# Second cross-attention of a two-layer kernel, regrouped: four groups of four heads in place of four tiles of tokens

## What was changed

Stage C is grouped by heads instead of tokens. Four heads lie in 32 rows of the queries, so a group's scores come from four products of 32 rows and 128 columns, one for each token tile, and the groups are interleaved. Four groups have a bank each. The sums of the exponentials are taken on VectorE, and GpSimd multiplies the exponentials by the reciprocals before they are transposed. When all four groups are transposed, four products of 512 columns, with the values (32 columns of weights) as the stationary side, write the output already transposed, each into 32 partitions of one bank. One evacuation, four output products and one residual follow. The key block shrinks to a quarter, and `head_in` is a new constant of it. The diff by engines, in the order GpSimd, ScalarE, VectorE, TensorE (indentation cut by eight):

```diff
-VW = H0 * HD1 + H0
-PV, OT, OUT = slice(0, NG1 * VW), slice(144, 272), slice(272, 400)
+VW = H0 * HD1
...
 key1 = sb("key1", [P, P])
-kblk1 = sb("kblk1", [P, NB, H1, KEYS])
+head_in = sb("head_in", [P, H0])
+kblk1 = sb("kblk1", [P, NB, H0, KEYS])
...
-max1, inv1 = (sb(n, [P, 2, H1]) for n in ("max1", "inv1"))
+max1, sum1, inv1 = (sb(n, [P, 2, NJ * H0]) for n in ("max1", "sum1", "inv1"))
...
-pt1 = sb("pt1", [P, 2, SEQ])
-o1, ot1 = (sb(n, [P, 2, P]) for n in ("o1", "ot1"))
+pt1 = sb("pt1", [P, NG1, SEQ])
+ot1 = sb("ot1", [P, SEQ])
...
-tile_bank = [5, 6, 7, 1]
+group_bank = [5, 6, 7, 1]
+PV, OUT1 = 5, 6
...
-        for b in range(NB):
-            last = nc.gpsimd.tensor_tensor(kblk1[:, b], spread(key1[:, b * KEYS:(b + 1) * KEYS], 1, H1),
-                                           spread(C["head16"], 2, KEYS), ALU.mult)
-        last.then_inc(sem["kblk1_ready"], 1)
+        nc.gpsimd.tensor_tensor(kblk1[:], spread(key1[:].rearrange("p (b k) -> p b k", b=NB), 2, H0),
+                                spread(spread(head_in[:], 1, NB), 3, KEYS), ALU.mult).then_inc(
...
+        def probs1(*groups):
+            if c is None:
+                return
+            for g in groups:
+                pool.wait_ge(sem["inv_ready1"], NG1 * c + g + 1)
+                nc.gpsimd.tensor_tensor(heads(ex1[:, g % 2], NJ * H0), heads(ex1[:, g % 2], NJ * H0),
+                                        spread(inv1[:, g % 2], 2, KEYS), ALU.mult).then_inc(sem["probs_ready1"], 1)
...
             nc.gpsimd.tensor_copy(row[:, d % 2, :, 2 * D].bitcast(U32), C["place"][:, d * NJ:(d + 1) * NJ]).then_inc(
                 sem["rows_kept"], 1)
+        probs1(0, 1)
         if a is not None:
             pool.wait_ge(sem["inv_ready0"], a + 1)
             nc.gpsimd.tensor_tensor(heads(pn0[:], NJ * H0), heads(ex0[:], NJ * H0), spread(inv0[:], 2, KEYS),
                                     ALU.mult).then_inc(sem["probs_ready0"], 1)
             if a == 0:
                 prepare_values1()
+        probs1(2)
+        spare(0, 1, 2, 3, 8, 9)
+        probs1(3)
+        if a is not None:
             rstd_of(SB, a, "B")
             if a + 1 < NB:
                 rstd_of(SA, a + 1, "A")
-        spare(0, 1, 2, 3, 8, 9)
         if d is not None:
...
-        def exp1(j):
+        def exp1(g):
             if CC:
-                act.wait_ge(sem["shift_ready1"], NJ * c + j + 1)
-                nc.scalar.activation(ex1[:, j % 2], sh1[:, j % 2], ACT.Exp, scale=HD1 ** -0.5).then_inc(
+                act.wait_ge(sem["shift_ready1"], NG1 * c + g + 1)
+                nc.scalar.activation(ex1[:, g % 2], sh1[:, g % 2], ACT.Exp, scale=HD1 ** -0.5).then_inc(
                     sem["exp_ready1"], 1)
-        def probs_t1(j):
+        def probs_t1(g):
             if CC:
-                evacuate(pt1[:, j % 2], bank[tile_bank[j]][:], "pt_psum1", NJ * c + j + 1, "pt_ready1")
-        def out_t1(j):
+                evacuate(pt1[:, g], bank[group_bank[g]][:], "pt_psum1", NG1 * c + g + 1, "pt_ready1")
+        def out_t1():
             if CC:
-                evacuate(ot1[:, j % 2], bank[tile_bank[j]][:, OT], "ot_psum1", NJ * c + j + 1, "ot_ready1")
+                evacuate(ot1[:], bank[PV][:], "pv_psum1", c + 1, "ot_ready1")
...
         exp1(3)
         if A:
             evacuate(pt0[:], bank[0][:], "pt_psum0", a + 1, "pt_ready0")
-        out_t1(0)
         probs_t1(2)
         hidden(6)
         spare(5)
-        out_t1(1)
         probs_t1(3)
         hidden(7)
         spare(6)
-        out_t1(2)
+        out_t1()
         spare(7)
         if A:
             evacuate(xt_b[:, a % 2], bank[0][:], "xt_psum_B", a + 1, "xt_ready_B")
-        out_t1(3)
         if B:
...
-        def softmax1(j):
+        def softmax1(g):
             if not CC:
                 return
-            s = heads(bank[tile_bank[j]][:], H1)
-            dve.wait_ge(sem["scores_psum1"], NJ * c + j + 1)
-            link(reduce(max1[:, j % 2], s, ALU.max), "C")
-            if j >= 2:
-                dve.wait_ge(sem["exp_ready1"], NJ * c + j - 1)
-            tt(heads(sh1[:, j % 2], H1), s, spread(max1[:, j % 2], 2, KEYS), ALU.subtract).then_inc(
+            s = heads(bank[group_bank[g]][:], NJ * H0)
+            dve.wait_ge(sem["scores_psum1"], NG1 * c + g + 1)
+            link(reduce(max1[:, g % 2], s, ALU.max), "C")
+            if g >= 2:
+                dve.wait_ge(sem["exp_ready1"], NG1 * c + g - 1)
+            tt(heads(sh1[:, g % 2], NJ * H0), s, spread(max1[:, g % 2], 2, KEYS), ALU.subtract).then_inc(
                 sem["shift_ready1"], 1)
-        def normalise1(j):
+        def sums1(g):
             if not CC:
                 return
-            pv = bank[tile_bank[j]][:, PV].rearrange("p (c v) -> p c v", c=NG1)
-            dve.wait_ge(sem["pv_psum1"], NJ * c + j + 1)
-            link(nc.vector.reciprocal(inv1[:, j % 2].rearrange("p (c h) -> p c h", c=NG1),
-                                      pv[:, :, H0 * HD1:VW]), "C")
-            tt(o1[:, j % 2].rearrange("p (c h d) -> p c h d", c=NG1, h=H0),
-               pv[:, :, 0:H0 * HD1].rearrange("p c (h d) -> p c h d", h=H0),
-               spread(inv1[:, j % 2].rearrange("p (c h) -> p c h", c=NG1), 3, HD1), ALU.mult).then_inc(
-                   sem["o_ready1"], 1)
-        def residual1(j):
+            dve.wait_ge(sem["exp_ready1"], NG1 * c + g + 1)
+            link(reduce(sum1[:, g % 2], heads(ex1[:, g % 2], NJ * H0), ALU.add), "C")
+            nc.vector.reciprocal(inv1[:, g % 2], sum1[:, g % 2]).then_inc(sem["inv_ready1"], 1)
+        def residual1():
             if not CC:
                 return
-            if j == 0:
-                dve.wait_ge(sem["xcb_ready"], c + 1)
-                if c >= 2:
-                    dve.wait_ge(sem["rows_kept"], c - 1)
-            dve.wait_ge(sem["out_psum1"], NJ * c + j + 1)
-            tt(xd[:, c % 2, j], xcb[:, j], bank[tile_bank[j]][:, OUT], ALU.add).then_inc(sem["x_ready1"], 1)
...
             tt(heads(sh0[:], NJ * H0), scores, spread(max0[:], 2, KEYS), ALU.subtract).then_inc(
                 sem["shift_ready0"], 1)
+        sums1(0)
+        sums1(1)
+        if A:
             if first:
                 prepare_values1()
             dve.wait_ge(sem["exp_ready0"], a + 1)
...
         softmax1(2)
         spare(4)
-        normalise1(0)
         softmax1(3)
-        normalise1(1)
+        sums1(2)
         spare(5)
         if A:
             dve.wait_ge(sem["out_psum0"], a + 1)
@@ -846,26 +853,22 @@
                 sem["xb_ready"], 1)
             dve.wait_ge(sem["xb_ready"], a + 1)
             norm_stats(SB, a, "B", 1.0, LN_EPS, xb[:, a % 2])
-            if a + 1 < NB:
-                norm_stats_a(a + 1)
-        residual1(0)
+        sums1(3)
+        if A and a + 1 < NB:
+            norm_stats_a(a + 1)
         if CC and DD and d % GB == GB - 1:
             slot_starts()
             slot_experts()
             slot_rows(d // GB)
-        normalise1(2)
         spare(6)
         if A:
             norm_apply(SB, a, "B", xn_b, xb[:, a % 2])
-        residual1(1)
-        normalise1(3)
         spare(7)
         if A and a + 1 < NB:
             norm_apply(SA, a + 1, "A", xn_a, xa[:, a + 1])
-        residual1(2)
         if A:
             argmax0()
-        residual1(3)
+        residual1()
         if B:
...
-        def scores1(j):
+        def scores1(*groups):
             if not CC:
                 return
-            if j == 0:
+            if 0 in groups:
                 pe.wait_ge(sem["q1_ready"], c + 1)
-            if j == 3 and DD:
+            if 3 in groups and DD:
                 pe.wait_ge(sem["ranks_read"], d + 1)
-            mm(bank[tile_bank[j]][:], q1[:, cols(j)], flat(kblk1[:, c])).then_inc(sem["scores_psum1"], 1)
-        def probs_t1(j):
+            for j in range(NJ):
+                for g in groups:
+                    own = slice(g * P // NG1, (g + 1) * P // NG1)
+                    last = mm(bank[group_bank[g]][:, cols(j)], q1[own, cols(j)], flat(kblk1[own, c]))
+                    if j == NJ - 1:
+                        last.then_inc(sem["scores_psum1"], 1)
+        def probs_t1(g):
             if CC:
-                pe.wait_ge(sem["exp_ready1"], NJ * c + j + 1)
-                transposes(bank[tile_bank[j]], ex1[:, j % 2], NG1, "pt_psum1")
-        def values1(j):
+                pe.wait_ge(sem["probs_ready1"], NG1 * c + g + 1)
+                transposes(bank[group_bank[g]], ex1[:, g % 2], NJ, "pt_psum1")
+        def values1():
             if not CC:
                 return
-            pe.wait_ge(sem["pt_ready1"], NJ * c + j + 1)
+            pe.wait_ge(sem["pt_ready1"], NG1 * (c + 1))
             for g in range(NG1):
-                last = mm(bank[tile_bank[j]][:, g * VW:(g + 1) * VW], pt1[:, j % 2, cols(g)], vblk1[:, c, g])
+                last = mm(bank[PV][g * P // NG1:(g + 1) * P // NG1, :], vblk1[:, c, g], pt1[:, g])
             last.then_inc(sem["pv_psum1"], 1)
-        def out_t1(j):
```

(61 more changed lines are left out.)

## The computation

```python
qh = _split_heads(q @ w_q.T + b_q)          # 16 heads, 8 wide
kh = _split_heads(k @ w_k.T + b_k)
vh = _split_heads(v @ w_v.T + b_v)
scores = jnp.einsum('bhqd,bhkd->bhqk', qh, kh) / jnp.sqrt(jnp.float32(d_k))
attn = jax.nn.softmax(scores, axis=-1)
out = jnp.einsum('bhqk,bhkd->bhqd', attn, vh)
return out.transpose(0, 2, 1, 3).reshape(B, S, H * d) @ w_o.T + b_o
...
x = x + _L0_xattn_ref(_layernorm(x), ctx_1024, mask, ...)      # stage A
x = x + _L0_ffn_ref(_layernorm(x), ...)                        # stage B, 32 experts
x = x + _L1_xattn_ref(_layernorm(x), ctx_1024, ctx_1024, ...)  # stage C
x = x + _L1_ffn_ref(_layernorm(x), ...)                        # stage D, 8 experts
```

## Where the time went without the edit

| | before |
|---|---|
| times of three runs | 284.2, 284.44 and 287.08 us; median 284.44 |
| span of the profiled execution | 282.5 us |
| TensorE matmuls busy (PE) | 228.3 us, 81% |
| VectorE (DVE) | 162.6 us, 58% |
| ScalarE (ACT) | 111.5 us, 39% |
| GpSimd (POOL) | 91.5 us, 32% |
| chain of waits that ended last | PE 64%, DVE 20%, ACT 5%, issue 3%, POOL 3% |
| step of c = 1 (107 to 148 us) | PE busy 35.8 us of 41.0, DVE 27.5, ACT 16.0, POOL 11.9 |

### Its profile

How to read it: one execution, slowest core, us unless ns; L and a number is a source line. 1 busy time by engine, 2 the same in 40 slices (tenths; PEclk the granted TensorE clock), 3 DMA queues, 4 the chain that set the end, 5 groups by cost and what they waited for, 6 DMA issues and landing times.

```text
span 282.5 us, 4329 instructions
## 1 busy us (share of the span) xinstructions
PE 228.3 (81%) x1264; PEld 161.0 (57%) x1264; DVE 162.6 (58%) x563; ACT 111.5 (39%) x210; POOL 91.5 (32%) x107
## 2 busy tenths in 40 slices
PE   0783279977999987899969998678999696999970
PEld 0362154434455762456744556455888595899960
DVE  3697740346745679377657365493866584255540
ACT  1101012332345433425423335335665354477730
POOL 4047200121301114301346025053362477145451
PEclk9998557999999999999997999999999979799996
DMA  6992000000000000000020007244010044223300
GB/s 210 414 424 114 0 0 2 0 0 0 0 2 0 2 0 2 0 0 0 2 76 0 0 19 206 71 115 112 26 62 25 5 139 131 74 79 95 81 14 0
DMA packets 9975, 17.68 MB, mean 63 GB/s; under 512 B 1857, under 2 KB 7621, under 8 KB 9698
## 3 DMA queue, kind: packets, MB, share of 16 engines
q1 hardware_dynamic: 7314, 8.18, 9.7%
q10 hardware_dynamic: 720, 5.55, 4.8%
q0 software_dynamic: 1920, 3.69, 4.1%
HBM read 12.01 MB, written 6.31 MB: 65 GB/s over the span
## 4 chain that ended last, share of the span: by engine, by line
PE 64%; DVE 20%; ACT 5%; issue 3%; POOL 3%; DMA 2%; SPq 0%; ACTq 0%; DVEq 0%; POOLq 0%
PE bank L893 56%; PE bank L903 6%; DMA pk<-pack 2%; POOL kblk L312 1%; DVE xn_c L633 1%; DVE sh L538 1%; DVE max L541 1%; DVE xn_d L633 1%; PE bank L949 1%; DVE st_B L622 1%; DVE st_A L622 1%; ACT pt L403 1%; DVE x_b L538 1%; POOL pn L368 1%; DVE xn_b L633 1%
## 5 line engine op out<-in xcount | busy, mean ns | idle before, releaser
L331 POOL DMA_INDIRECT out<-x_a x30 | 29.5, 982 | 40.4 <-DVE x_a L644 38.4
L893 PE MATMUL bank<-xt_b,w 128*128 128x512 f32 x64 | 36.4, 652 | 2.8 <-ACT oht L403 2.8
L893 PE MATMUL bank<-ht,w 128*128 128x512 f32 x64 | 33.2, 603 | 0.0
L403 ACT ACTIVATE ht<-bank,pk 128x512 f32<-128x512 f32 x32 | 21.9, 683 | 22.4 <-PE bank L893 22.3
L541 DVE TENSOR_REDUCE max<-bank 128x16 f32<-128x512 f32 x20 | 13.6, 681 | 21.9 <-PE bank L893 21.8
L381 POOL DMA_INDIRECT sorted_tokens<-row,pos x16 | 15.9, 991 | 16.9 <-DVE pos L658 12.4
L444 ACT ACTIVATE ex<-sh 128x512 f32<-128x512 f32 x16 | 10.1, 630 | 26.9 <-DVE sh L538 26.7
L893 PEld LDWEIGHTS bank<-vblk,pt 128*128 128x128 f32 x128 | 15.9, 193 | 3.5 <-ACT pt L403 2.0
L893 PEld LDWEIGHTS bank<-xt_b,w 128*128 128x128 f32 x64 | 11.6, 204 | 10.7 <-issue 7.9
L893 PE MATMUL bank<-vblk,pt 128*128 128x36 f32 x128 | 15.9, 270 | 1.6 <-ACT pt L403 1.6
L403 ACT ACTIVATE pt<-bank 128x512 f32<-128x512 f32 x20 | 11.8, 591 | 13.1 <-PE bank L903 13.1
(11 more groups left out here) (207 smaller groups left out, 510.7 us busy)
## 6 DMA issues: line engine op xcount, KB each, us to landing
slot_in<-sorted_tokens SPq DMA_DIRECT2D x30, 128.5 KB, 2.0
fc<-fc_in ACTq DMA_DIRECT2D x1, 2048.0 KB, 10.6
proj<-proj_in ACTq DMA_DIRECT2D x1, 2048.0 KB, 15.7
sorted_tokens<-empty_row SPq DMA_DIRECT2D x13, 128.5 KB
w<-w_in ACTq DMA_DIRECT2D x2, 512.0 KB, 5.7
x_a<-x_in SPq DMA_DIRECT2D x1, 768.0 KB, 7.8
cst<-consts SPq DMA_DIRECT2D x1, 695.0 KB, 6.7
pk<-pack SPq DMA_DIRECT2D x1, 577.0 KB, 5.4
```

The costliest lines, as they stand in the source:

```text
L331: nc.gpsimd.indirect_dma_start(out=out_rows, out_offset=bass.IndirectOffsetOnAxis(ap=down[:, r, D:].bitcast(U32), axis=0), in_=down[:, r, ...
L403: nc.scalar.activation(dst, src, func, **kw).then_inc(sem[ready], 1)
L893: return nc.tensor.matmul(dst, lhsT, rhs, start=start, stop=stop)
```

## A guess before measuring

The prediction took TensorE to bind in the second attention's four steps: 13 us saved on score products, value products and transposes, less 8.5 us for the added chain, net about 4.5 us faster, giving 280 us, range 272.5 to 287 us.

## On the chip

Run time went up by 11.7%.

The changed kernel takes 318.19 us (median of four runs, 317.36 to 319.67) against 284.62 us before: a ratio of 1.117 with a 95% interval of 1.110 to 1.123, so 33.6 us slower. I had forecast 280 us. The profiled execution took 318.76 us with a span of 317.0 us.

A forecast was written before the change was run, and what follows sets the result against it.

The forecast's parts named there:

- The longer chain: Sum, reciprocal and GpSimd product between exponential and transpose, mostly hidden: 2.1 us charged per batch, 8.5 us in all.
- TensorE binds: In the four second-attention steps, matmuls follow almost without gaps and PE has 64% of the chain of waits.
- Products in different strips of the array: Second attention's score and value products partly overlap on TensorE: about 2.0 us each per batch instead of 3.6 and 3.2.
- The strongest way to the other side: No strip overlap, 0.4 us saved per batch, last group's wait 1.5 to 2 us per step: 289 us; slower overall: 0.23.

## Looking back

### Why the prediction was wrong

The kernel went from 284.62 to 318.19 us (ratio 1.117), where I had forecast 280 us. The main cause of the 33.6 us is the normalisation of the exponentials ahead of their transposes. In the changed kernel a row sum and a reciprocal on VectorE and a product on GpSimd stand between the exponential and the transposes of each of the 16 groups (four per batch), and TensorE idles 33.0 us for them, against 0.6 us ahead of the same transposes before. With the GpSimd product left out and the transposes waiting for the exponential alone the kernel took 284.96 us, a ratio of 1.003 to the kernel before, so the loss is gone.

**The longer chain was priced at 2.1 us per batch, as most of it would hide behind the first layer's products.** This is the step that failed. The waits were 33.0 us over four batches, 8.3 us each. My charge was about the durations of one chain (0.69 us for the sum, 0.25 for the reciprocal, 1.05 for the product), and I allowed for one late sum, that of the last group. But the sums of the first, the third and the fourth group all came late: each stands in the fixed order of VectorE behind other work, and a part of that work waits for TensorE, which is itself waiting for a sum. The first groups alone cost 13.2 us of idle time, for their sums stand behind the second group's shift and the first attention's maximum and shift. The fourth group of the second batch shows the circle: its exponentials were ready at 140.57 us, and its sum started at 146.69, behind a residual that waited for a TensorE product, which stood behind the late third group. Moving the four sums forward, with nothing else changed, brought 18 us (299.94 us). Leaving out GpSimd's product alone brought 20 us (298.35 us). Both together brought about 26 us (292.4 us), so the place of the sums and the length of the chain are each worth over half when taken away singly, and they overlap.

**The granted clock was missing from my sum.** After a wait of 3.45 us the clock stood at 0.50 for the next 5.8 us, and a pair of products took 1.70 instead of 0.86 us. TensorE's busy time rose from 228.3 to 233.3 us with 16 us less to do, at a mean clock of 0.868 against 0.938. Two useless products ahead of each wait, 27.5 us of work, made the kernel 5.4 us faster (312.81 us), at a mean clock of 0.922; the other products took about 15 us less, by TensorE's busy time. The busy time of the changed kernel gives 21 us (233.3 less 228.3, and the 16 us saved) as what slower products cost in all. Both are estimates.

**TensorE binds, so the spacing of its instructions counts.** The profile before bears this out (TensorE has 64% of the chain of waits that ended last), the one after does not (49%). The profile before shows what binds there; it does not show what binds once TensorE has less work and its inputs take three more steps on two engines. Of the 16 us taken off TensorE nothing was left in the kernel that only lacked the product and the wait (284.96 us), and at most 7 us in the one that had no sums either (278.09 us, ratio 0.976). In the first of these about 9 us went into more idle time, among it waits for VectorE, the exponentials and the sorting of tokens, and about 6 us into slower products, at a mean clock of 0.907.

**Products in different strips of the array were to overlap in part: about 2.0 us per batch for the scores instead of 3.6, and 2.0 for the values instead of 3.2.** The direction was right and the size too cautious: 16 us were saved where I had 13. The 16 score products of 32 rows take 2.2 us a batch, and the four value products of 32 columns 0.99 us, or 0.25 us each where a full one takes 0.86. The Trainium skill ("TensorE: Matmul & The Clock Gate", Part 3) says that products in different strips run concurrently, and gives about threefold for four strips of rows with 512 columns; the trace agrees: four strips of columns give a factor of 3.5, and three strips of rows in turn, with 128 columns, give 0.09 us a product against 0.27 us where one strip was used alone.

**The strongest way to the other side was that the strips do not overlap and the wait for the last group costs 1.5 to 2 us in each step: 289 us.** The strips do overlap. The last group's wait was 2.5 to 3.5 us in three of the four batches, and I had no wait at all for the first and the third group, which cost 23.6 us together.

**The sums as work on VectorE were not priced,** as VectorE was 58% busy. With nobody waiting for them, the kernel with the sums took 284.96 us and the one without them 278.09 us, on another chip; the ratios to the kernel before, 1.003 and 0.976, make it 7 to 8 us for 12.4 us of busy time (164.7 against 152.3 us on VectorE). The old design had the sums from four extra columns in the value products, at no cost on VectorE; its reciprocals and its product were there.

### What to carry to other kernels

Before moving work from behind a product to ahead of it, write down for each engine's fixed order what stands in front of the new instruction, and ask whether any of that waits for the engine that will now wait. The durations of the chain are only its lower bound: here 2 us of instructions became waits of up to 4.8 us. And price an idle gap on TensorE with the slow products behind it, not by the gap alone.

### What the runs showed of the hardware

- Four products with 32 columns of weights and 512 moving columns in float32, each into its own 32 partitions of one bank, take 0.99 us together (103.61 to 104.60), where one full product takes 0.86 us. Each of them is two instructions, and I had not expected the overlap to survive that: in the trace the eight instructions start as two volleys of four, 0.45 us apart.
- Twelve products of 32 rows and 128 moving columns that alternate over three strips and banks take 1.10 us, 0.09 us each; four in one strip and one bank take 1.09 us, 0.27 us each. In the trace instructions start 0.11 us apart in the single strip, and three at a time, every 0.11 us, where three strips alternate. Whether the strips or the banks make the difference was not separated.
- A kernel can get faster by useless TensorE work: 27.5 us of it took 318.19 us down to 312.81.
